# Cross-attention and FFN with an in-kernel weight quantiser: part of the scale search goes from VectorE and ScalarE to GpSimd

## The chip, the core and the metric

The kernel runs on one core of a Trainium2 chip, as one program. The metric is the device time of one launch in microseconds; of several runs the median counts. The core's engines each work through their own queue of instructions in order and meet only at semaphores: TensorE (PE) for matrix products, VectorE (DVE), ScalarE (ACT), GpSimd (POOL), and SyncE (SP), which issues most of the transfers.

## What is computed

Input X is 8 batches of 256 rows and 256 columns. Layer 0 is a small cross-attention to 64 context rows and an FFN whose weights are rounded to a 4 bit format; layer 1 is the part of interest here: an attention with 16 query heads, 4 key heads and rotary embedding, over 64 context keys and 256 own keys, and then an FFN whose weights `w_fc` and `w_proj` are quantised in blocks of 64 by a search over 16 scales:

```python
for s in SHRINKS:                     # 16 values, 0.4 to 1.0
    scale = base * s                  # base = max |w| of the block / 15
    deq = clip(round(wb / scale), -15, 15) * scale
    err = sum((deq - wb) ** 2)        # over the block of 64
    upd = err < best_err
    best_err, best_scale = where(upd, err, best_err), where(upd, scale, best_scale)
...
q, k = rope(rms_norm(x @ wq)), rope(rms_norm(x @ wk))
attn = softmax(q @ concat(k_ctx, k).T + masks);  x = x + (attn @ concat(v_ctx, v)) @ wo
x = x + relu(layernorm(x) @ w_fc_q.T) ** 2 @ w_proj_q.T
```

The search needs only the weights, so the kernel does it beside the attention, in pieces.

## The kernel before

The weights lie in SBUF as magnitudes `mag`, 128 partitions by 4096, already divided by the block's base. One **search unit** is one of the 16 scales on one of 8 pieces of 512 columns. It has four operations: `round` (ACT writes `near`, an 8 bit number, that is 15 less the clipped and rounded magnitude), `distance` (DVE, line 105: `off` = minus mag over shrink, less near), `square` (ACT, line 112, in place, with the scale and a bias folded in) and `total` (DVE, line 118: the sum over each block of 64 into `err`). The first eight scales (64 units) are done in the first part of the program, the other eight (units 0 to 63 of the object named "c") in the attention of layer 1.

That attention is a pipeline of 64 pairs of heads. Each engine has a loop `for s in range(FIRST, CUT)` with one pair of heads a step, FIRST = -8, CUT = 50, and behind it an order written out by hand for the last pairs, mixed with the start of the FFN. There is no planner: what stands in the code is the order in the queue. An operation in the loop is called with an offset, such as `maxima(s + 4, 0)`, and does nothing where its number is outside 0 to 63. A head goes through: `score` (PE, into one of three PSUM banks), `maxima` (DVE), `biases` (POOL, L2531, two columns), `exps` (ACT, L2208), `inverses` (DVE), `highs` (ACT, L2221) and `rests` (DVE, L2741), which split the probabilities into two bf16 parts, then a transposing transfer and the product with the values. Besides, each step prepares one block of queries and keys: products on PE, squares on ACT, rope on DVE, and on POOL the additions `rotate_q` (L2466, 128x512) and `turned_k` (L2500, 128x128), the norm (`means`, `roots`, `scales`, L2474, L2483, L2492) and the key parts (L2508, L2516, L2522). `turn_q` (PE) transposes the rotated queries.

In the loop the unit worked on is n = s + 8 (`EARLY = 8`): ACT does its round and, later in the same step, its square; DVE does its distance after `rests(s + 3, 1)` and before `maxima(s + 4, 1)`; its total follows one step later. So n and s are both even or both odd. POOL's loop is written two pairs behind in its count: its `biases(s + 2, 0)` belongs to the pair whose maxima DVE takes at its own `maxima(s + 4, 0)`. POOL's step s + 2 runs beside DVE's step s. Every eighth step DVE adds the finished attention of a batch to X (L2753), before the total.

Of the kernel before, what the change touches and what calls it, by code (L numbers as in the profile page):

```python
# [23 lines left out]
ALU = mybir.AluOpType  # L24
# [6 lines left out]
TT = S // P  # L31
# [36 lines left out]
class Search:  # L68
# [53 lines left out]
    def choose(self, dve, link):  # L122
# [9 lines left out]
        link(nc.vector.tensor_reduce(sb["best"][:], cand.rearrange("p i k -> p k i"), AX, ALU.min))  # L132

# [1565 lines left out]
def block_cd(nc, dr, sb, out):  # L1699


    with ExitStack() as ctx:
# [56 lines left out]
        mean_done, root_done, k_turned, k_normed = (sem(x) for x in ("mean_done", "root_done", "k_turned", "k_normed"))  # L1759
# [68 lines left out]
        find = Search(nc, sb, sem, "c", NB)  # L1828
# [5 lines left out]
        EARLY, LOADED = 8, STEPS - 4  # L1834

# [17 lines left out]
        def _(pe):  # L1853
# [11 lines left out]
            @within  # L1865
            def project_q(m):
                g, B, t = unit_of(m)
                part(pe, q_squared, m)
                part(pe, q_roped, m)
                w = [sb[k][:, :, g * REP * HD:(g + 1) * REP * HD] for k in ("wq_hi", "wq_lo")]  # L1870
                three(p_q[:].rearrange("p a d -> p (a d)"), xT(B, t), w).then_inc(q_out, 1)

            @within
            def project_kv(m):
                g, B, t = unit_of(m)
                part(pe, kv_act, m)
# [14 lines left out]
            def score(p, i):  # L1891
# [3 lines left out]
                pe.wait_ge(xq_lo, unit_at(g, b, 1) + 1)  # L1895
                for t in range(TT):
                    pe.wait_ge(k_moved[t], 16 * (NG * b + g + 1))
# [275 lines left out]
        def _(act):  # L2173
# [10 lines left out]
            def square_k(m):  # L2184
                g, B, t = unit_of(m)
                act.wait_ge(kv_out, m + 1)
                part(act, q_scaled, m - 1)
# [5 lines left out]
            @within  # L2193
            def turn_q(m):
                g, B, t = unit_of(m)
                act.wait_ge(xq_out, m + 1)

                part(act, scored, head(B - 1, 2 * g + 2, 0))
                nc.scalar.copy(qT_hi[:, REP * g:REP * (g + 1), t * P:(t + 1) * P], p_xq[:]).then_inc(xq_hi, 1)  # L2199
# [26 lines left out]
            def values(p):  # L2226
                b, j = p // NP, p % NP
                act.wait_ge(o_out, NP * b + j + 1)

                part(act, wo_done, NP * b + j - 1)  # L2230
# [40 lines left out]
            for s in range(FIRST, CUT):  # L2271
# [8 lines left out]
                find_square(s + EARLY)  # L2280
# [178 lines left out]
        def _(pool):  # L2459
# [10 lines left out]
            def means(m):  # L2470
# [4 lines left out]
                                        ).then_inc(mean_done, 1)  # L2475

            @within
            def roots(m):
                t = m % 2
                pool.wait_ge(mean_done, m + 1)  # L2480
# [3 lines left out]
                                        ).then_inc(root_done, 1)  # L2484

            @within
            def scales(m):
                g, B, t = unit_of(m)
                pool.wait_ge(root_done, m + 1)
# [13 lines left out]
            def normed_k(m):  # L2503
                t = m % 2
                pool.wait_ge(k_turned, m + 1)
                pool.wait_ge(root_done, m + 1)
# [19 lines left out]
            def biases(p, i):  # L2526
# [5 lines left out]
                                        ).then_inc(bias_done, 1)  # L2532

# [148 lines left out]
        def _(dve):  # L2682
# [196 lines left out]
            for s in range(FIRST, CUT):  # L2879
# [7 lines left out]
                find_total(s - 1 + EARLY)  # L2887
# [3 lines left out]
                find_distance(s + EARLY)  # L2891
# [362 lines left out]
```

## Time and profile before

| what | us |
|---|---|
| median of 3 runs (856.14 to 857.28) | 856.97 |
| the profiled execution | 855.05 |
| its span, first to last instruction | 853.2 |
| DVE busy / ACT busy / PE busy / POOL busy | 771.1 / 715.5 / 710.3 / 448.7 |

The 1.9 us between span and execution lie outside the first and last instruction. From the slices of the page one reads the stages: the first part up to about 250 us, the attention of layer 1 up to about 750 us, with DVE and ACT at 9 tenths and more in every slice between 280 and 650 us, and the FFN behind it. A busy time counts an instruction from its record's start to its end, and on DVE and ACT one record begins before the one ahead of it has ended. What an instruction costs its engine's queue is therefore the distance from its start to the next start, which is less than its own duration.

### The profile page before, as it was taken

Reading aid. Unit: us, or ns where it says so; the run is one execution under the profiler, and the core shown is the slowest. Engines: PE = TensorE matmul, PEld = TensorE weight load, DVE = VectorE, ACT = ScalarE, POOL = GpSimd, SP = SyncE. Lnnn points to the kernel's source line nnn. Section 1 sums busy time; section 2 is a strip of 40 time slices with the busy share of each in tenths; the row PEclk is TensorE's granted clock in tenths of the full one; section 3 lists DMA queues with packets and bytes.
Section 4 is the critical chain, followed back from the end, with each engine's and each line's share of the span. In section 5 each row is a group of like instructions: output and inputs, shape, how many; then the busy total and the mean of one; then the engine's idle time right before and its main releaser. Section 6 shows DMA issues by size and latency. Waiting matters only on the chain. (4 is left out here: it accounts for less than half of the span.)

```text
span 853.2 us, 19486 instructions
## 1 busy us (share of the span) xinstructions
PE 710.3 (83%) x5912; PEld 515.1 (60%) x5980; DVE 771.1 (90%) x1808; ACT 715.5 (84%) x2233; POOL 448.7 (53%) x876
## 2 busy tenths in 40 slices
PE   2774796886616799999999999999999878789997
PEld 2333574655204577777777777777776566657665
DVE  4799888998889999999999999999999799997664
ACT  2564799999977999999999999999999787765542
POOL 4712552455308666666666666665666556455200
PEclk9977898898859999999999999999999999999999
DMA  9412000002180354554444455545453525530001
GB/s 247 182 50 99 1 1 1 2 1 99 28 169 11 75 83 86 85 85 86 81 83 80 75 85 81 84 83 85 85 85 57 87 58 95 126 75 26 1 25 50
DMA packets 175687, 61.78 MB, mean 72 GB/s; under 512 B 155616, under 2 KB 173280, under 8 KB 175328
## 3 DMA queue, kind: packets, MB, share of 16 engines
q1 hardware_dynamic: 172656, 57.78, 34.2%
q10 hardware_dynamic: 2928, 2.75, 1.2%
q8 instruction: 49, 0.80, 0.4%
q14 instruction: 54, 0.44, 0.2%
HBM read 16.46 MB, written 2.10 MB: 22 GB/s over the span
## 5 line engine op out<-in xcount | busy, mean ns | idle before, releaser
L2208 ACT ACTIVATE c_p_s<-c_p_s,c_nbias,c_qrms 128x192 f32<-128x192 f32 (+1 forms) x256 | 206.9, 1072 | 12.7 <-POOL c_nbias L2531 12.6
L2221 ACT ACTIVATE c_parts<-c_p_s,c_rinv 128x192 bf16<-128x192 f32 (+1 forms) x256 | 159.6, 1003 | 3.0 <-DVE c_rinv L2732 2.8
L2208 ACT ACTIVATION_READ_ACCUMULATOR c_p_s<-c_p_s,c_nbias,c_qrms 128x1 f32 x256 | 161.0, 737 | 0.0
L112 ACT ACTIVATE off<-off,back 128x512 f32<-128x512 f32 x128 | 128.8, 1031 | 1.6 <-DVE off L105 1.6
L98 ACT ACTIVATE near<-mag,fifteen 128x512 uint8<-128x512 f32 x128 | 127.6, 1020 | 1.3 <-PEq L137 1.3
L2741 DVE SCALAR_TENSOR_TENSOR c_parts<-c_p_s,c_rinv,c_parts 128x192 bf16<-128x192 f32 (+1 forms) x256 | 110.9, 476 | 3.9 <-ACT c_parts L2221 3.9
L2180 ACT ACTIVATE c_junk<-c_p_q 128x128 bf16<-128x128 f32 x256 | 102.9, 836 | 7.3 <-PE c_p_q L1858 7.3
L1907 PE MATMUL c_p_s<-c_kT,c_qT_hi 128*128 128x128 bf16 (+1 forms) x512 | 100.0, 247 | 0.0
L2180 ACT ACTIVATION_READ_ACCUMULATOR c_junk<-c_p_q 128x1 f32 x256 | 96.8, 764 | 0.0
L2531 POOL TENSOR_TENSOR c_nbias<-c_smax,c_qrms 128x2 f32<-128x2 f32 x128 | 26.0, 203 | 132.9 <-DVE c_smax L2723 132.5
L2723 DVE TENSOR_REDUCE c_smax<-c_p_s 128x1 f32<-128x192 f32 (+1 forms) x256 | 95.3, 415 | 0.0
L105 DVE SCALAR_TENSOR_TENSOR off<-mag,near 128x512 f32<-128x512 f32 x128 | 89.2, 708 | 1.1 <-ACT near L98 1.1
L118 DVE TENSOR_REDUCE err<-off 128x8 f32<-128x512 f32 x128 | 84.4, 673 | 1.1 <-ACT off L112 1.0
L2466 POOL TENSOR_TENSOR c_rot<-c_rc,c_rs 128x512 f32<-128x512 f32 x64 | 81.8, 1278 | 6.4 <-PE c_p_xq L1887 4.2
L2483 POOL TENSOR_TENSOR c_rms<-c_mean,neghalf 128x5 f32<-128x5 f32 x64 | 75.7, 1183 | 0.7
L2231 ACT CAST vf_hi<-c_p_o 128x512 bf16<-128x512 f32 x64 | 71.8, 1121 | 3.3 <-PE c_p_o L1936 3.3
L2199 ACT CAST c_qT_hi<-c_p_xq 128x512 bf16<-128x512 f32 x64 | 71.5, 1118 | 2.0 <-PE c_p_xq L1887 2.0
L1954 PE MATMUL c_p_y<-wo_hi,vf_hi 128*128 128x256 bf16 x256 | 70.1, 274 | 3.3 <-DVE vf_lo L2759 3.3
L1858 PE MATMUL c_p_q<-wq_lo,xT_hi 128*128 128x512 bf16 x127 | 49.1, 387 | 25.9 <-PEq L137 20.8
L1954 PE MATMUL c_p_y<-wo_hi,vf_lo 128*128 128x256 bf16 x256 | 70.2, 274 | 0.0
L1954 PE MATMUL c_p_y<-wo_lo,vf_hi 128*128 128x256 bf16 x256 | 70.1, 274 | 0.0
L1905 PE MATMUL c_p_s<-kcT_hi,c_qT_hi 128*128 128x64 bf16 x256 | 49.3, 192 | 23.8 <-DVE c_parts L2741 15.3
(253 smaller groups left out, 2704.0 us busy)
## 6 DMA issues: line engine op xcount, KB each, us to landing
X<-in_x ACTq DMA_DIRECT2D x4, 512.0 KB, 11.4
vc<-in_wq SPq DMA_DIRECT2D x1, 2048.0 KB, 7.6
vc<-in_wo SPq DMA_DIRECT2D x1, 2048.0 KB, 7.7
vc<-a_zero SPq DMA_DIRECT2D x2, 1024.0 KB, 9.2
c_pT<-c_parts SPq DMA_TRANSPOSE x128, 3.3
out<-X SPq DMA_DIRECT2D x8, 256.0 KB, 2.3
vc<-in_up SPq DMA_DIRECT2D x2, 512.0 KB, 8.8
vc<-in_down SPq DMA_DIRECT2D x2, 512.0 KB, 13.0
```

Of the source, the lines that this page charges most:

```text
L98: self.nc.scalar.activation(self.near(n), self.mag(u), ACT.Relu, bias=self.sb["fifteen"][:, 0:1], scale=-float(INVERSES[self.first + b])). ...
L105: self.nc.vector.scalar_tensor_tensor(self.off(n), self.mag(u), -float(INVERSES[self.first + b]), self.near(n), ALU.mult, ALU.subtract).th ...
L112: self.nc.scalar.activation(self.off(n), self.off(n), ACT.Square, bias=self.sb["back"][:, x:x + 1], scale=float(SHRINKS[x])).then_inc(self ...
L118: self.nc.vector.tensor_reduce(self.sb["err"][:, self.first + b, u * self.CB:(u + 1) * self.CB], self.off(n).rearrange("p (a b) -> p a b", ...
L1907: last = nc.tensor.matmul(own, q[x], k[y], start=False, stop=m == 2, skip_group_check=True)
L1954: last = nc.tensor.matmul(p_y[:, t, :], o[x], w[y], start=j == 0 and i == 0 and t == 0 and n == 0, stop=h == NH - 1 and n == 2, skip_group ...
L2180: last = nc.scalar.activation(junk[:, r], p_q[:, r, :], ACT.Square, accum_out=ssq[:, t, r:r + 1])
L2208: last = nc.scalar.activation(s, s, ACT.Exp, bias=nbias[:, n % 4, t:t + 1], scale=qrms[:, 2 * j + i, t:t + 1], accum_out=rsum[:, n % 4, t: ...
L2221: last = nc.scalar.activation(parts[:, j % 2, i, at], p_s[n % 3][:, at], ACT.Copy, scale=rinv[:, n % 4, t:t + 1])
L2466: nc.gpsimd.tensor_tensor(rot[:, t, 0:REP], rc[:, 0:REP], rs[:, 0:REP], ALU.add).then_inc(q_rotated, 1)
L2723: last = nc.vector.tensor_reduce(smax[:, n % 4, t:t + 1], p_s[n % 3][:, OFF[t]:OFF[t] + ROW[t]], AX, ALU.max, negate=True)
L2741: last = nc.vector.scalar_tensor_tensor(parts[:, j % 2, i, ALL + OFF[t]:ALL + OFF[t] + ROW[t]], p_s[n % 3][:, at], rinv[:, n % 4, t:t + 1] ...
```

## The change

**The search.** A class `LateSearch` takes the place of `Search` for the second half of the units. Its odd units below 52 are called late: 1, 3, ... 51, which are 26 of 64. Their distance and square go to POOL, as three operations: `late_shrink` (off = near times shrink less 15 times shrink, from 8 bit to fp32), `late_distance` (off = off + mag) and `late_square` (off = off times off). DVE no longer does the distance of a late unit, ACT no longer its square; ACT still rounds it and DVE still totals it, two steps later than before. The buffers `near` and `off` are given out by a table, so that late units have two of the four and two of the three.

**The waits.** Some waits that program order already grants are gone (PE, ACT), and two semaphores of the norm become one.

```diff
+    LAST, RINGS = 52, 55
+            self.near_of[n] = n % 4 if n >= self.RINGS else 2 + n // 2 % 2 if late else made % 2
+            self.off_of[n] = n % 3 if n >= self.RINGS else 1 + n // 2 % 2 if late else 0
+    def is_late(self, n):
+        return n % 2 == 1 and n < self.LAST
+    def late_shrink(self, pool, b, u):
+        n = self.UNITS * b + u
+        shrink = float(SHRINKS[self.first + b])
+        pool.wait_ge(self.rounded, n + 1)
+        if self.off_before[n] is not None:
+            pool.wait_ge(self.summed, self.total_at[self.off_before[n]])
+        self.nc.gpsimd.tensor_scalar(self.off(n), self.near(n), shrink, -float(np.float32(15.0 * shrink)),
+                                     ALU.mult, ALU.add).then_inc(self.late_made, 1)
+    def late_distance(self, pool, b, u):
+        n = self.UNITS * b + u
+        pool.wait_ge(self.late_made, 3 * (n // 2) + 1)
+        self.nc.gpsimd.tensor_tensor(self.off(n), self.off(n), self.mag(u), ALU.add).then_inc(self.late_made, 1)
+    def late_square(self, pool, b, u):
+        n = self.UNITS * b + u
+        pool.wait_ge(self.late_made, 3 * (n // 2) + 2)
+        self.nc.gpsimd.tensor_tensor(self.off(n), self.off(n), self.off(n), ALU.mult).then_inc(self.late_made, 1)
+    def total(self, dve, b, u):
+        n = self.UNITS * b + u
+        if self.is_late(n):
+            dve.wait_ge(self.late_made, 3 * (n // 2) + 3)
+        else:
+            dve.wait_ge(self.squared, self.made_at[n])
...
+        find = LateSearch(nc, sb, sem, "c", NB, EARLY)
...
             def project_q(m):
-                part(pe, q_squared, m)
                 part(pe, q_roped, m)
             def project_kv(m):
-                part(pe, kv_act, m)
                 part(pe, kv_dve, m)
             def score(p, i):
-                pe.wait_ge(xq_lo, unit_at(g, b, 1) + 1)
-                for t in range(TT):
-                    pe.wait_ge(k_moved[t], 16 * (NG * b + g + 1))
+                if h % REP == 0:
+                    pe.wait_ge(xq_lo, unit_at(g, b, 1) + 1)
+                    for t in range(TT):
+                        pe.wait_ge(k_moved[t], 16 * (NG * b + g + 1))
             def square_k(m):
-                part(act, q_scaled, m - 1)
             def turn_q(m):
-                part(act, scored, head(B - 1, 2 * g + 2, 0))
             def values(p):
-                part(act, wo_done, NP * b + j - 1)
...
# ACT's loop
-                find_square(s + EARLY)
+                if not find.is_late(s + EARLY):
+                    find_square(s + EARLY)
# POOL's loop
                 biases(s + 2, 0)
                 rotate_q(s + 5)
+                if find.is_late(s - 3 + EARLY):
+                    find_shrink(s - 3 + EARLY)
+                    find_late(s - 3 + EARLY)
+                if find.is_late(s - 4 + EARLY):
+                    find_late_square(s - 4 + EARLY)
                 biases(s + 2, 1)
# DVE's loop
-                find_total(s - 1 + EARLY)
+                if not find.is_late(s - 1 + EARLY):
+                    find_total(s - 1 + EARLY)
+                if find.is_late(s - 3 + EARLY):
+                    find_total(s - 3 + EARLY)
                 rests(s + 3, 0)
                 turn_q(s + 6)
                 rests(s + 3, 1)
-                find_distance(s + EARLY)
+                if not find.is_late(s + EARLY):
+                    find_distance(s + EARLY)
                 maxima(s + 4, 1)
```

On POOL, in the middle of the loop, one step before the change, from the first bias to the next first bias (`c_nbias` is the bias, `c_rot` the rotation of queries or keys, `c_rms` the norm):

```order
L2531 TENSOR_TENSOR c_nbias<-c_smax,c_qrms 128x2
L2466 TENSOR_TENSOR c_rot<-c_rc,c_rs 128x512
L2531 TENSOR_TENSOR c_nbias<-c_smax,c_qrms 128x2
L2500 TENSOR_TENSOR c_rot<-c_rc,c_rs 128x128
L2492 TENSOR_SCALAR c_qrms<-c_rms 128x4
L2508 TENSOR_SCALAR c_kn<-c_rot,c_rms 128x128
L2516 CAST c_k_parts<-c_kn 128x128
L2474 TENSOR_SCALAR c_mean<-c_ssq 128x5
L2522 TENSOR_TENSOR c_k_parts<-c_kn,c_k_parts 128x128
L2483 TENSOR_TENSOR c_rms<-c_mean,neghalf 128x5
```

The same engine and place after the change, in a step with an even count, from `c_rms` to the key rotation (L2618 is now the bias, L2553 the query rotation, L2587 the key rotation):

```order
L2570 TENSOR_TENSOR c_rms<-c_mean,neghalf 128x5
L2618 TENSOR_TENSOR c_nbias<-c_smax,c_qrms 128x2
L2553 TENSOR_TENSOR c_rot<-c_rc,c_rs 128x512
L203 TENSOR_SCALAR off<-near 128x512
L209 TENSOR_TENSOR off<-off,mag 128x512
L2618 TENSOR_TENSOR c_nbias<-c_smax,c_qrms 128x2
L2587 TENSOR_TENSOR c_rot<-c_rc,c_rs 128x128
```

Shrink and distance of a late unit stand between the query rotation and the second bias. In the next step, with an odd count, its square (L214) stands at the same place alone.

On DVE after the change, the end of a step with an odd count and the following step with an even count up to its second maximum (L222 is the total, L2845 the rests, L2827 the maxima, L2863 and L2818 the low parts of values and queries, L187 the distance):

```order
L222 TENSOR_REDUCE err<-off 128x8
L2845 SCALAR_TENSOR_TENSOR c_parts<-c_p_s,c_rinv,c_parts 128x192
L2845 SCALAR_TENSOR_TENSOR c_parts<-c_p_s,c_rinv,c_parts 128x320
L2818 TENSOR_TENSOR c_qT_lo<-c_p_xq,c_qT_hi 128x4x128
L2845 SCALAR_TENSOR_TENSOR c_parts<-c_p_s,c_rinv,c_parts 128x192
L2845 SCALAR_TENSOR_TENSOR c_parts<-c_p_s,c_rinv,c_parts 128x320
L2827 TENSOR_REDUCE c_smax<-c_p_s 128x1 x2
...
L2845 SCALAR_TENSOR_TENSOR c_parts<-c_p_s,c_rinv,c_parts 128x192
L2845 SCALAR_TENSOR_TENSOR c_parts<-c_p_s,c_rinv,c_parts 128x320
L187 SCALAR_TENSOR_TENSOR off<-mag,near 128x512
L2827 TENSOR_REDUCE c_smax<-c_p_s 128x1 x2
```

The distance is gone from the odd step and stays, at its old place, in the even one. There is still one total in each step. DVE's even steps run beside POOL's even steps, the ones that hold shrink and late distance.

## Rows read from the trace of the kernel before

**Rows 1.** Page, part 1: busy us, share of the span and count of each engine.
```profile
PE 710.3 (83%) x5912; PEld 515.1 (60%) x5980; DVE 771.1 (90%) x1808; ACT 715.5 (84%) x2233; POOL 448.7 (53%) x876
```

**Rows 2.** Busy time by stretch: length, PE, PEld, DVE, ACT, POOL, PE clock, DMA.
```profile
300.00:650.00 350.00, 336.40 (x3207) 257.03 (x3251) 350.00 (x917) 350.00 (x1298) 221.34 (x479) 1.00 0.48 83
```

**Rows 3.** Timeline of DVE, one even step: start us, us, engine, line, operation, tiles.
```profile
483.47 0.68 DVE L105 SCALAR_TENSOR_TENSOR off<-mag,near 128x512 f32<-128x512 f32 x1
484.07 0.75 DVE L2723 TENSOR_REDUCE c_smax<-c_p_s 128x1 f32<-128x192 f32 x2
...
487.18 0.75 DVE L2723 TENSOR_REDUCE c_smax<-c_p_s 128x1 f32<-128x192 f32 x2
...
490.67 0.68 DVE L105 SCALAR_TENSOR_TENSOR off<-mag,near 128x512 f32<-128x512 f32 x1
```

**Rows 4.** Groups of DVE from 300 to 650 us, shapes apart: count, busy, mean ns.
```profile
L105 DVE SCALAR_TENSOR_TENSOR off<-mag,near 128x512 f32<-128x512 f32 x48 | 32.7, 682 | 0.0
...
L2753 DVE TENSOR_TENSOR X<-c_p_y,X 128x512 f32<-128x512 f32 x6 | 4.0, 671 | 0.0
```

**Rows 5.** Timeline of ACT, same step.
```profile
485.14 1.19 ACT L112 ACTIVATE off<-off,back 128x512 f32<-128x512 f32 x1
485.76 0.94 ACT L2208 ACTIVATE c_p_s<-c_p_s,c_nbias,c_qrms 128x192 f32<-128x192 f32 x1
```

**Rows 6.** Timeline of POOL, same step, in brackets the idle time before.
```profile
484.90 0.20 POOL L2531 TENSOR_TENSOR c_nbias<-c_smax,c_qrms 128x2 f32<-128x2 f32 x1 [2.15 <-DVE c_smax L2723]
485.05 0.45 POOL L2500 TENSOR_TENSOR c_rot<-c_rc,c_rs 128x128 f32<-128x128 f32 x1
...
485.88 0.37 POOL L2508 TENSOR_SCALAR c_kn<-c_rot,c_rms 128x128 f32<-128x128 f32 x1
486.32 0.29 POOL L2516 CAST c_k_parts<-c_kn 128x128 bf16<-128x128 f32 x1
...
488.51 0.19 POOL L2531 TENSOR_TENSOR c_nbias<-c_smax,c_qrms 128x2 f32<-128x2 f32 x1
488.66 1.27 POOL L2466 TENSOR_TENSOR c_rot<-c_rc,c_rs 128x512 f32<-128x512 f32 x1
```

**Rows 7.** Groups of POOL over the whole trace, shapes apart.
```profile
L2466 POOL TENSOR_TENSOR c_rot<-c_rc,c_rs 128x512 f32<-128x512 f32 x64 | 81.8, 1278 | 6.4 <-PE c_p_xq L1887 4.2 <-DVE c_rs L2690 2.1
...
L1129 POOL TENSOR_SCALAR drop<-keep 128x512 f32<-128x512 f32 x1 | 0.6, 619 | 0.1
L1127 POOL CAST keep<-a_mask 128x512 f32<-128x512 uint8 x1 | 0.6, 611 | 4.0 <-DMA a_mask<-in_mask 4.0
```

**Rows 8.** Timeline of DVE, two of its first distances in the attention.
```profile
256.65 1.31 DVE L105 SCALAR_TENSOR_TENSOR off<-mag,near 128x512 f32<-128x512 f32 x1
...
261.35 1.76 DVE L105 SCALAR_TENSOR_TENSOR off<-mag,near 128x512 f32<-128x512 f32 x1
```

**Rows 9.** Timeline of POOL at those two places.
```profile
256.14 1.27 POOL L2466 TENSOR_TENSOR c_rot<-c_rc,c_rs 128x512 f32<-128x512 f32 x1
257.37 0.91 POOL L2500 TENSOR_TENSOR c_rot<-c_rc,c_rs 128x128 f32<-128x128 f32 x1
...
261.30 1.26 POOL L2466 TENSOR_TENSOR c_rot<-c_rc,c_rs 128x512 f32<-128x512 f32 x1
```

**Rows 10.** A step with the addition to X: the distance on DVE.
```profile
476.28 0.68 DVE L105 SCALAR_TENSOR_TENSOR off<-mag,near 128x512 f32<-128x512 f32 x1
```

**Rows 11.** The same step: the rotation on POOL.
```profile
473.64 1.27 POOL L2466 TENSOR_TENSOR c_rot<-c_rc,c_rs 128x512 f32<-128x512 f32 x1
```

**Rows 12.** Waits from 300 to 650 us: who for whom, us in total, times, longest.
```profile
POOL c_nbias L2531 <- DVE c_smax L2723: 108.3, 48, 2.8
...
PE c_p_s L1905 <- DVE c_parts L2741: 5.6, 16, 0.8
```

**Rows 13.** Busy time by stretch while the attention fills up.
```profile
256.00:271.40 15.40, 10.39 (x81) 6.52 (x81) 13.78 (x28) 10.60 (x47) 14.17 (x27) 1.00 0.05 11
```

**Rows 14.** Timeline of POOL: its first wait for a maximum after that.
```profile
273.95 0.20 POOL L2531 TENSOR_TENSOR c_nbias<-c_smax,c_qrms 128x2 f32<-128x2 f32 x1 [1.29 <-DVE c_smax L2723]
```

More of the change, by code:

```diff
@@ L1758, in block_cd @@
         o_out, o_hi, o_lo, wo_done, y_added = (sem(x) for x in ("o_out", "o_hi", "o_lo", "wo_done", "y_added"))
-        mean_done, root_done, k_turned, k_normed = (sem(x) for x in ("mean_done", "root_done", "k_turned", "k_normed"))
+        rms_made, k_turned, k_normed = (sem(x) for x in ("rms_made", "k_turned", "k_normed"))
         GT = 4
@@ L1826, in w_raw @@
             return raw[2 * c // NCH][:, c % (NCH // 2) * CH:(c % (NCH // 2) + 1) * CH]
-        find = Search(nc, sb, sem, "c", NB)
         block = ctx.enter_context(nc.Block())
@@ L2474, in means @@
                 nc.gpsimd.tensor_scalar(mean[:, t], ssq[:, t], 1.0 / HD, RMS_EPS, ALU.mult, ALU.add
-                                        ).then_inc(mean_done, 1)
+                                        ).then_inc(rms_made, 1)
             @within
@@ L2479, in roots @@
                 t = m % 2
-                pool.wait_ge(mean_done, m + 1)
+                pool.wait_ge(rms_made, 2 * m + 1)
                 part(pool, k_rest, m - 1)
@@ L2483, in roots @@
                 nc.gpsimd.tensor_tensor(rms[:, t], mean[:, t], sb["neghalf"][:, 0:REP + 1], ALU.pow
-                                        ).then_inc(root_done, 1)
+                                        ).then_inc(rms_made, 1)
             @within
@@ L2488, in scales @@
                 g, B, t = unit_of(m)
-                pool.wait_ge(root_done, m + 1)
+                pool.wait_ge(rms_made, 2 * m + 2)
                 part(pool, exp_done, head(B - 1, 2 * g + 2, 0))
@@ L2505, in normed_k @@
                 pool.wait_ge(k_turned, m + 1)
-                pool.wait_ge(root_done, m + 1)
+                pool.wait_ge(rms_made, 2 * m + 2)
                 part(pool, k_rest, m - 1)
@@ L2532, in biases, with find_shrink, find_late, find_late_square @@
                                         ).then_inc(bias_done, 1)
+            @within
+            def find_shrink(n):
+                find.late_shrink(pool, n // find.UNITS, n % find.UNITS)
+            @within
+            def find_late(n):
+                find.late_distance(pool, n // find.UNITS, n % find.UNITS)
+            @within
+            def find_late_square(n):
+                find.late_square(pool, n // find.UNITS, n % find.UNITS)
             def deviation(i):
```

47 lines of the change are left out of this document (added).

## The prediction, made before the changed kernel had been run

> **What bounds the kernel now.** I read the page's busy times first [rows 1]: DVE leads with 90% of the span, ACT and PE follow close, POOL is at 53%. Then the stretch from 300 to 650 us, the steady part of the attention [rows 2]: DVE and ACT are covered by records for all of its 350.00 us, PE for 336.40 us. Records overlap on DVE and ACT, so this doesn't say which one is the bound. The timeline does. From one distance to the next DVE takes 490.67 - 483.47 = 7.20 us [rows 3], and each instruction there starts before the record ahead of it ends: no hole is left. In the same step POOL sits idle for 2.15 us before its second bias, and what it waits for is DVE's maximum [rows 6]; in 48 steps this is 108.3 us [rows 12]. On PE the scores wait for DVE's rests for 5.6 us in all [rows 12]. ACT has a little air: the second bias of the step ends at 485.10 and its exponential starts only at 485.76 [rows 5, 6], so a bias up to 0.66 us late costs nothing. DVE sets the pace, ACT is a hair behind, PE could save at most 350 - 336.4 = 13.6 us in this stretch.
>
> **What is taken away.** A distance costs DVE's queue 484.07 - 483.47 = 0.60 us [rows 3]. Of the 26 late units, units 5 to 51 are in the part where DVE is full: 24 x 0.60 = 14.4 us. Units 1 and 3 are done while the pipeline fills, where I count nothing. A square costs ACT 485.76 - 485.14 = 0.62 us [rows 5]; ACT loses 24 of those as well, so it stays just below DVE and doesn't become the bound. A little more comes back: 350 us over 48 steps is 7.29 us a step [rows 2, 4], against 7.20 in the step shown. Six additions to X at some 0.60 explain 3.6 of the 4.3 us [rows 4]; the rest is DVE waiting for ACT, which goes as ACT is relieved. I take 1 us for it (0 to 2).
>
> **What POOL takes on.** No row shows the shrink itself. The nearest are an operation with two immediates on 128x512 fp32, 619 ns, and a conversion of 128x512 from 8 bit to fp32, 611 ns [rows 7]. The shrink is both at once, so I take 0.62 us; the bounds are 0.6 and 1.27, the two-input addition of that size [rows 6]. Late distance and late square are such two-input operations: 1.27 us each. An operation that waits for the result of the one before it starts 0.07 us after that one's end (485.88 + 0.37 = 486.25, then 486.32) [rows 6]; one that doesn't starts 0.04 before it. Between second bias and first bias POOL needs 488.51 - 484.90 = 3.61 us, then 1.42 until the rotation ends [rows 6]. So a pair of steps costs POOL 2 x 5.03 + (0.58 + 0.07 + 1.27) + 1.24 = 13.2 us, and DVE's pair would be 14.4 - 0.6 = 13.8. POOL has room. By its sum alone the change would pay.
>
> **Where it lands.** The place of the late distance decides. The distance that stays on DVE reads two tensors in SBUF, `mag` and `near`, and rows 8 and 9 show what happens when POOL is busy with a two-input operation then. At 261.30 POOL starts a rotation, at 261.35 DVE a distance: POOL takes its normal 1.26, DVE takes 1.76 instead of 0.68. At 256.14 a rotation runs until 257.41; the distance of 256.65 takes 1.31. In both cases the distance ends 0.55 us after POOL's operation does, as if it had begun when POOL let go. It works the other way too: POOL's addition at 257.37 takes 0.91 instead of 0.45 [rows 6, 9], because the distance was in front. So the two exclude each other, and the later one waits out the other. In the steady part the distance falls just into POOL's idle 2.15 us, 0.74 us after the rotation's end (488.66 + 1.27 = 489.93, against 490.67) [rows 3, 6], and costs nothing.
>
> The Trainium skill has this as a rule: "SBUF — State Buffer", section "Who interferes with whom", says that a VectorE instruction with two SBUF inputs contends with a GpSimd instruction that reads SBUF, and that the one that issues first blocks the other altogether. The trace agrees, by the 1.76 us at 261.35. The rule speaks against this change.
>
> The change fills that hole in every even step, the steps in which DVE still has a distance. Shrink: 489.89 to 490.51. Late distance: starts at 490.51 + 0.07 = 490.58 to 490.59, ends at 491.86. DVE's distance arrives at 490.67, 0.08 to 0.09 us after the late distance has begun. At 0.05 us DVE lost [rows 8, 9], so it loses here: it ends at 491.86 + 0.55 = 492.41 instead of 491.35, which is 1.06 us more. What is queued behind it on DVE is the second maximum, for which POOL's bias and ACT's exponential wait, so the step is longer by that amount. The bias is then ready at once, so POOL is in phase with DVE again at the next step, and the same meeting repeats. In the odd steps the square (two-input too) meets no distance and costs nothing.
>
> Even units from 8 to 52 are 23 meetings. Five of these steps (units 16, 24, 32, 40, 48) have the addition to X, which puts the distance later against POOL: the rotation ends at 474.91, the late distance would run until 474.91 + 0.66 + 1.27 = 476.84, the distance arrives at 476.28 and would end at 477.39 instead of 476.96 [rows 10, 11]: 0.43 us. Sum: 18 x 1.06 + 5 x 0.43 = 21.2 us lost. The lower bound is 0.1 a meeting (1.8 + 0.5 us), if DVE comes first; then POOL's late distance waits instead and ends some 1.14 us after DVE's (by 0.32 after the end for an operation of 0.45 us [rows 8, 9]), at 492.49, and the bias is 0.4 us late, inside ACT's 0.66.
>
> **The fill.** From 256 to 271.4 us POOL is busy for 14.17 of 15.40 us [rows 13] and doesn't wait for a maximum until 273.95, where it waits 1.29 [rows 14]. Unit 1 adds 1.92 and 1.24 there, unit 3 adds 1.92 into that gap, 0.63 too much: 3.8 us, less the 0.46 us that the distance of unit 1 cost POOL at 257.37. DVE is busy for 13.78 of the same 15.40 us and gets lighter, so not all of the 3.3 need reach the end. Bounds 0 and 3.4; I take 2.5.
>
> **The waits left out.** All of them were granted when reached, and PE and ACT are not the bound: 0, with 0 to 1 us gained in the last 200 us, where PE sets the chain.
>
> **Sum.** 21.2 - 14.4 - 1 + 2.5 = +8.3 us. The profiled execution was 855.05 us (span 853.2 and 1.9 around it), so 863.4; it lay 1.9 us under the median of the runs, 856.97, which gives **865.3 us**.
>
> **Rivals.**
> *The distance comes first (faster).* The mechanism is the same exclusion with the other winner. It needs the late distance to start no earlier than about the distance does, so a shrink that takes 0.08 to 0.1 us more than 0.62. Then 18 meetings cost at most 0.1, the five of the additions 0.43, and PE, which is then near its own floor, some 1 us: -14.4 - 1 + 1.8 + 2.2 + 1 + 2.5 = -7.9, **849 us**. For it: the margin is only 0.09 us, and no row shows an 8 bit shrink. Against it: both nearest rows say 0.61 to 0.62.
>
> The Trainium skill gives this rival a figure: "GPSIMD Engine Reference", section "3.1 Elementwise — side-by-side cycle accounting", has 512 elements in a tight loop at 768 ns. By it the shrink would end at 490.66 and the distance would win. No run here shows the shrink, and the 611 ns of the conversion are below that figure, so I hold to the rows.
>
> *Some steps lose and some don't.* A lost meeting or an addition to X shifts the phase, and the two alternate. Between the sums above: **853 to 860 us**. For it: steps differ by 0.1 us already (7.29 against 7.20). Against it: every even step starts from the same point, the bias right behind the maximum.
>
> *No exclusion matters and the fill costs nothing.* -14.4 - 1 = -15.4, cut to 13.6 by PE: **843 us**. Against it stand rows 8 and 9.
>
> **Chances.** Forecast 0.56; distance first 0.22; mixed 0.16; full gain 0.06. A change under 0.2% (1.7 us) can't be told from none; of the mixed case 0.06 lies above that on the fast side, 0.06 within it, 0.04 on the slow side. Faster: 0.22 + 0.06 + 0.06 = 0.34; within 0.06; slower 0.56 + 0.04 = 0.60. The likeliest case by itself spans 860 (fill free, fewer meetings lost) to 870 (each odd step held up a little by ACT or PE). The range has to reach the first rival: 848 to 870.
>
> **What would show it.** In the changed profile: the group of the distance in the steady part splits by nothing but its mean; at about 1.7 us instead of 0.68 the forecast holds, at 0.68 to 0.8 the rival does, and then late distances of about 1.9 us instead of 1.27 stand on POOL. The shrink's duration decides it: 0.62 or over 0.7. Distance to distance on DVE, two steps, should be 14.9 us instead of 14.4. POOL's wait for the maximum should shrink but not vanish. If the late distance were longer and the bias more than 0.66 us late, ACT would show idle time ahead of its exponential; I expect none. The prediction is wrong if a two-input operation on POOL overlaps a distance with both at normal length.

## The result and the profile after

| | median, us | lowest to highest | runs |
|---|---|---|---|
| before | 856.56 | 855.69 to 857.28 | 4 |
| after | 848.63 | 847.75 to 849.92 | 4 |

The ratio is 0.9915, 95% interval 0.9903 to 0.9927: 7.3 us faster (6.3 to 8.3); the two medians lie 7.9 us apart. The forecast was 865.3 us and slower. What happened is the rival "the distance comes first", which was priced at 849 us. The profiled execution's span went from 853.2 to 845.9 us.

The page of the kernel after, to be laid beside [rows 1]:

```profile
span 845.9 us, 19016 instructions
PE 705.9 (83%) x5912; PEld 518.1 (61%) x5980; DVE 755.6 (89%) x1782; ACT 699.6 (83%) x2207; POOL 530.5 (63%) x954
```

The stretch from 300 to 650 us, columns as in [rows 2]:

```profile
300.00:650.00 350.00, 340.40 (x3313) 266.44 (x3361) 349.88 (x923) 348.42 (x1316) 302.79 (x563) 1.00 0.49 85
```

And the line of the distance, with its lowest, middle and highest duration in ns, which answers to [rows 4]:

```profile
L187 DVE SCALAR_TENSOR_TENSOR off<-mag,near x26: 676/686/1295, 301.9 to 634.2; 128x512 f32<-128x512 f32 x26
```

POOL carries 302.79 us of the 350 instead of 221.34, DVE is still covered throughout, and the middle distance takes 0.69 us, not the 1.7 that I expected. So the meeting in the even step was not lost. The timeline of an ordinary even step, DVE first, then POOL, is to be laid beside [rows 3, 6]:

```profile
483.75 0.68 DVE L2818 TENSOR_TENSOR c_qT_lo<-c_p_xq,c_qT_hi 128x512 bf16<-128x512 f32 x1
484.35 0.87 DVE L2845 SCALAR_TENSOR_TENSOR c_parts<-c_p_s,c_rinv,c_parts 128x192 bf16<-128x192 f32 x2
485.13 0.68 DVE L187 SCALAR_TENSOR_TENSOR off<-mag,near 128x512 f32<-128x512 f32 x1
485.73 0.75 DVE L2827 TENSOR_REDUCE c_smax<-c_p_s 128x1 f32<-128x192 f32 x2
...
483.12 1.27 POOL L2553 TENSOR_TENSOR c_rot<-c_rc,c_rs 128x512 f32<-128x512 f32 x1
484.48 0.62 POOL L203 TENSOR_SCALAR off<-near 128x512 f32<-128x512 uint8 x1
485.19 1.76 POOL L209 TENSOR_TENSOR off<-off,mag 128x512 f32<-128x512 f32 x1
486.91 0.19 POOL L2618 TENSOR_TENSOR c_nbias<-c_smax,c_qrms 128x2 f32<-128x2 f32 x1
```

DVE's distance starts at 485.13 and takes its plain 0.68; POOL's late distance starts some 0.05 us later (0.04 to 0.06 in the ordinary even steps) and takes 1.76 instead of 1.27. The exclusion is there as foretold, with the other winner, and the rival's price for it is right: the late distance ends at 486.95, which is 1.14 after the distance's 485.81. The price falls on POOL, whose wait for the maximum shrank from 108.3 us in 48 steps [rows 12] to 19.2 in the stretch 300 to 640, so an ordinary pair of steps does not pay for it. Two of the 18 ordinary meetings were different. The first, at 301.90, met the end of the shrink and took 0.84. In the one at 343.58 POOL's record starts first, by 13 ns, and DVE won all the same:

```profile
343.57 1.82 POOL L209 TENSOR_TENSOR off<-off,mag 128x512 f32<-128x512 f32 x1
...
343.58 0.68 DVE L187 SCALAR_TENSOR_TENSOR off<-mag,near 128x512 f32<-128x512 f32 x1
```

The next distance on DVE is 13.78 us on (two steps; before 490.67 + 7.19 - 483.47 = 14.39, by [rows 3] and the next one at 497.86). That is 0.61 less for one distance off DVE (0.60 forecast) and one square off ACT (0.62); the gain fits either, and no run takes away only one of the two.

In the five steps with the addition to X the meeting is lost. POOL's late distance at 470.21 is in front of the one on DVE at 470.75, which takes 1.28:

```profile
469.50 0.62 POOL L203 TENSOR_SCALAR off<-near 128x512 f32<-128x512 uint8 x1
470.21 1.27 POOL L209 TENSOR_TENSOR off<-off,mag 128x512 f32<-128x512 f32 x1
...
470.75 1.28 DVE L187 SCALAR_TENSOR_TENSOR off<-mag,near 128x512 f32<-128x512 f32 x1
```

The chain of waits of the kernel after shows the same from above. Among its 195 longest pieces these are distances (start, length, what). Up to 618 us the distance stands in it five times, each 56.3 us behind the last, that is every eighth step; the sixth is a meeting with unit 51's square.

```profile
358.14 1.21 DVE off L187
414.40 1.29 DVE off L187
470.75 1.28 DVE off L187
527.07 1.29 DVE off L187
583.42 1.29 DVE off L187
618.79 1.16 DVE off L187
```

Where the 7.3 us come from, by the start of the same unit's distance in both profiles:

```profile
300.50 0.68 DVE L105 SCALAR_TENSOR_TENSOR off<-mag,near 128x512 f32<-128x512 f32 x1
621.89 0.68 DVE L105 SCALAR_TENSOR_TENSOR off<-mag,near 128x512 f32<-128x512 f32 x1
```

```profile
301.90 0.84 DVE L187 SCALAR_TENSOR_TENSOR off<-mag,near 128x512 f32<-128x512 f32 x1
611.60 0.68 DVE L187 SCALAR_TENSOR_TENSOR off<-mag,near 128x512 f32<-128x512 f32 x1
```

Unit 8 comes 1.4 us later (the fill). From unit 8 to unit 52 it is 309.70 us instead of 321.39: 11.7 gained. By terms: 22 odd units times 0.60 = 13.2, less 5 x 0.60 = 3.0 for the add steps and 0.2 for the meeting at 301.90, which leaves 1.7. I put that down to DVE's waits for ACT, as in the forecast; no run shows it by itself. Behind unit 52 the kernel gives 3.0 back (1.4 - 11.7 + 3.0 = -7.3). Of that, 0.5 is the distance at 618.79; the rest I can't name for sure, as said under "Open".

### The profile page after: what moved, and what is told of

Same layout as the page of the kernel before. It is cut to its first block, busy times and chain, and to the rows that moved or that the text cites. A ratio compares the mean times of both kernels' runs of the same rounds, so it can differ in the third digit from the quotient of the medians.

```text
span 845.9 us, 19016 instructions
## 1 busy us (share of the span) xinstructions
PE 705.9 (83%) x5912; PEld 518.1 (61%) x5980; DVE 755.6 (89%) x1782; ACT 699.6 (83%) x2207; POOL 530.5 (63%) x954
## 4 chain that ended last, share of the span: by engine, by line
DVE 38%; PE 12%; ACT 10%; issue 6%; POOL 3%; DMA 0%; POOLq 0%; DVEq 0%; SPq 0%; ACTq 0%
DVE c_parts L2845 8%; DVE c_smax L2827 8%; DVE c_rs L2794 4%; PE c_p_s L2084 4%; ACT c_p_s L2296 3%; DVE err L222 3%; DVE vf_lo L2863 3%; DVE c_rc L2789 3%; DVE c_qT_lo L2818 3%; PE c_p_y L2100 2%; PE c_p_o L2100 2%; ACT c_parts L2309 2%; ACT c_junk L2271 2%; DVE off L187 1%; PE c_p_q L1950 1%
## 5 line engine op out<-in xcount | busy, mean ns | idle before, releaser
L2296 ACT ACTIVATE c_p_s<-c_p_s,c_nbias,c_qrms 128x192 f32<-128x192 f32 (+1 forms) x256 | 166.9, 768 | 12.8 <-POOL c_nbias L2618 12.7
L2309 ACT ACTIVATE c_parts<-c_p_s,c_rinv 128x192 bf16<-128x192 f32 (+1 forms) x256 | 131.6, 690 | 4.6 <-DVE c_rinv L2836 4.3
L2845 DVE SCALAR_TENSOR_TENSOR c_parts<-c_p_s,c_rinv,c_parts 128x192 bf16<-128x192 f32 (+1 forms) x256 | 110.8, 477 | 4.0 <-ACT c_parts L2309 3.9
L2296 ACT ACTIVATION_READ_ACCUMULATOR c_p_s<-c_p_s,c_nbias,c_qrms 128x1 f32 x256 | 107.0, 435 | 0.0
L2827 DVE TENSOR_REDUCE c_smax<-c_p_s 128x1 f32<-128x192 f32 (+1 forms) x256 | 95.4, 416 | 2.3 <-PE c_p_s L1998 2.1
L2271 ACT ACTIVATE c_junk<-c_p_q 128x128 bf16<-128x128 f32 x256 | 81.5, 502 | 10.6 <-PE c_p_q L1950 10.6
L2553 POOL TENSOR_TENSOR c_rot<-c_rc,c_rs 128x512 f32<-128x512 f32 x64 | 82.0, 1282 | 6.2 <-DVE c_rs L2794 3.5
L2271 ACT ACTIVATION_READ_ACCUMULATOR c_junk<-c_p_q 128x1 f32 x256 | 74.3, 433 | 0.0
L1998 PE MATMUL c_p_s<-c_kT,c_qT_lo 128*128 128x128 bf16 (+1 forms) x256 | 64.0, 250 | 0.0
L179 ACT ACTIVATE near<-mag,fifteen 128x512 uint8<-128x512 f32 x64 | 60.7, 953 | 1.3 <-PEq L229 1.3
L2000 PE MATMUL c_p_s<-causal,ident 128*128 128x128 bf16 x256 | 56.9, 222 | 0.0
L1998 PEld LDWEIGHTS c_p_s<-c_kT,c_qT_hi 128*128 128x128 bf16 x512 | 51.0, 100 | 4.0 <-issue 0.6
L2024 PE MATMUL c_p_o<-c_pT,vc 128*128 128x256 bf16 x384 | 52.6, 273 | 0.0
```

What stands on the lines that cost most here:

```text
L179: self.nc.scalar.activation(self.near(n), self.mag(u), ACT.Relu, bias=self.sb["fifteen"][:, 0:1], scale=-float(INVERSES[self.first + b])). ...
L1998: last = nc.tensor.matmul(own, q[x], k[y], start=False, stop=m == 2, skip_group_check=True)
L2000: nc.tensor.matmul(own[:, t * P:(t + 1) * P], sb["ident16"][:], sb["causal"][:], start=False, stop=False, skip_group_check=True)
L2271: last = nc.scalar.activation(junk[:, r], p_q[:, r, :], ACT.Square, accum_out=ssq[:, t, r:r + 1])
L2296: last = nc.scalar.activation(s, s, ACT.Exp, bias=nbias[:, n % 4, t:t + 1], scale=qrms[:, 2 * j + i, t:t + 1], accum_out=rsum[:, n % 4, t: ...
L2309: last = nc.scalar.activation(parts[:, j % 2, i, at], p_s[n % 3][:, at], ACT.Copy, scale=rinv[:, n % 4, t:t + 1])
```

## The experiments

All ratios are to the kernel before, timed in runs on the same chip. The twelve kernels ran in three groups, on three chips.

### The two halves of the change

`waits_only`: the kernel before, with only the waits left out and the two semaphores of the norm made one. `search_only`: the kernel after, with the waits of PE and ACT put back (the norm keeps its one semaphore). Part of the edit of `search_only`, against the kernel after:

```diff
 def project_q(m):
+    part(pe, q_squared, m)
     part(pe, q_roped, m)
 def project_kv(m):
+    part(pe, kv_act, m)
     part(pe, kv_dve, m)
```

> The kernel before with only the waits left out (and the two norm semaphores made one); the search stays on VectorE and ScalarE. If the waits are worth nothing, as predicted, 856.5 us, no more than 1 us from before. Rival: the waits carried part of the gain of 8 us because PE, whose busy share rose to 340.4 of 350 us, was kept back by them; then 3 us or more faster than before.

> The changed kernel with the waits of before put back. If the search alone makes the gain, 848.6 to 849.6 us. By the rival that the waits matter once DVE is lighter, 851 us or more.

Measured: 858.45 us against 858.42, ratio 1.0008 (0.9990 to 1.0027), and 850.66 us, ratio 0.9916 (0.9894 to 0.9938). The waits show no gain (by the interval, 0.9 us faster to 2.3 slower), and the search alone has the ratio of the whole change, 0.9915. Its 850.66 us lies above the 848.6 to 849.6 that I expected; the kernel before was slower in this group too (858.42), so I go by the ratio.

### Who is first decides: moving DVE's distance back

`delay_ahead` puts two short operations ahead of DVE's distance in the even steps, `delay_behind` the same two behind it, as a control.

```diff
 rests(s + 3, 1)
+if 0 <= s + EARLY < LateSearch.LAST + 1 and s % 2 == 0:
+    nc.vector.memset(pause[:, s + EARLY + 0:s + EARLY + 1], 1.0)
+    nc.vector.memset(pause[:, s + EARLY + 1:s + EARLY + 2], 1.0)
 if not find.is_late(s + EARLY):
     find_distance(s + EARLY)
```

> The changed kernel with two one-column memsets on VectorE right ahead of the distance of every even step (27 steps). In the changed kernel the distance starts 0.05 us before POOL's late distance and wins the meeting; two memsets put it some 0.1 to 0.15 us later, behind the late distance. By the theory of exclusion it now loses: distances of about 1.75 us instead of 0.68 in the 18 steps without the addition to X, so 18 x 1.0 = 18 us more than the changed kernel, some 866 to 869 us. Rival: the two engines only share a bandwidth, or the place doesn't matter; then it costs what the memsets take, 2 to 5 us.

> The control: the same two memsets, but right behind the distance, ahead of the maximum. By the theory of exclusion the distance still wins and the cost is only the memsets' own, 23 x 0.15 = 3.5 us at most: 850 to 852 us. By the rival it costs the same as with the memsets ahead of the distance.

Measured: 849.71 us, 0.9910 (0.9885 to 0.9935), and 848.63, 0.9901 (0.9878 to 0.9924). No difference, because the tool was too weak: the two memsets together moved the distance by some 0.02 us, and their records even start 0.02 us behind that of the distance ahead of which they stand in the queue. But one meeting did tip, the one at 345.00, the same unit's as the one at 343.58 of the kernel after. DVE's timeline, then POOL's:

```profile
345.00 1.79 DVE L187 SCALAR_TENSOR_TENSOR off<-mag,near 128x512 f32<-128x512 f32 x1
...
344.98 1.27 POOL L209 TENSOR_TENSOR off<-off,mag 128x512 f32<-128x512 f32 x1
```

With a start 0.02 to 0.03 us behind POOL's, the distance took 1.79, and POOL's 1.27. One row bears out the mechanism, but the time shows nothing, so I made the delay larger: a reduction of 96 columns, again with a control.

```diff
 rests(s + 3, 1)
+if 0 <= s + EARLY <= LateSearch.LAST and s % 2 == 0:
+    k = (s + EARLY) // 2
+    nc.vector.tensor_reduce(pause[:, k:k + 1], sb["ident"][:, 0:96], AX, ALU.max)
 if not find.is_late(s + EARLY):
     find_distance(s + EARLY)
```

> The memsets of the run before took no time on VectorE's queue and moved the distance by only 0.02 us, and in the one meeting in which the late distance then started 0.026 us ahead of the distance, the distance took 1.79 us. So here the delay is real: a maximum over 96 columns of a constant into one column (0.16 us) right ahead of the distance in each even step. Theory of exclusion: the late distance now starts 0.1 us before the distance and wins in the 18 ordinary meetings, distances of about 1.7 us there, 18 x 1.0 + 24 x 0.16 = 22 us more than the changed kernel: some 870 us. Rival (place doesn't matter): 4 us more, 853 us.

> Control: the same reduction right behind the distance, ahead of the maximum. Both theories: distances stay at 0.68 us in ordinary steps, 0 to 4 us more than the changed kernel, 849 to 853 us.

Measured: 865.72 us, ratio 1.0112 (1.0068 to 1.0155), and 853.31, ratio 0.9962 (0.9943 to 0.9981). The same operation costs 12.4 us more on one side of the distance than on the other. The step with it ahead, on DVE, then on POOL:

```profile
495.29 0.24 DVE L3001 TENSOR_REDUCE c_pause<-ident 128x1 f32<-128x96 f32 x1
495.45 1.71 DVE L187 SCALAR_TENSOR_TENSOR off<-mag,near 128x512 f32<-128x512 f32 x1
...
494.63 0.62 POOL L203 TENSOR_SCALAR off<-near 128x512 f32<-128x512 uint8 x1
495.34 1.27 POOL L209 TENSOR_TENSOR off<-off,mag 128x512 f32<-128x512 f32 x1
```

And the group of the distance there, from 300 to 640 us (count, busy us, mean ns):

```profile
L187 DVE SCALAR_TENSOR_TENSOR off<-mag,near 128x512 f32<-128x512 f32 x24 | 36.1, 1503 | 0.0
```

With the reduction behind, first the timeline and then the group:

```profile
488.00 0.68 DVE L187 SCALAR_TENSOR_TENSOR off<-mag,near 128x512 f32<-128x512 f32 x1
...
488.05 1.76 POOL L209 TENSOR_TENSOR off<-off,mag 128x512 f32<-128x512 f32 x1
```

```profile
L187 DVE SCALAR_TENSOR_TENSOR off<-mag,near 128x512 f32<-128x512 f32 x26 | 21.1, 812 | 0.0
```

With the reduction ahead, POOL's late distance is in front by 0.11 us and the forecast's mechanism runs in full: an ordinary pair of steps takes 14.97 us from distance to distance, against 13.94 with the reduction behind, so a lost meeting costs 1.03 (forecast 1.06). Even the add steps then take the forecast's 0.43 (distances of 1.11), not the 0.60 of the kernel after. From unit 10's distance to unit 52's the one kernel takes 314.46 us (315.76 to 630.22), the other 299.18 (317.08 to 616.26): 15.3 more, of which the filling and the tail give 2.9 back. That DVE sets the pace of the changed kernel shows too: the reduction behind, on DVE alone, makes the pair of 13.78 longer by its whole 0.16. The reductions themselves are some 4 us of the 865.7 (23 x 0.16 = 3.7; between the medians of `reduce_behind` and after, from different groups of runs, 853.31 - 848.63 = 4.7). By this estimate it would be some 861 to 862 without them, inside the 860 to 870 that I gave for the likeliest case. The kernel after lies on the fast side of an edge, with some 0.05 us to spare.

### Why POOL was later than I had it

The shrink took exactly its forecast 0.62 us, yet POOL's late distance came 0.05 behind DVE's and not 0.08 ahead of it. The shrink itself starts late: 484.48, and the rotation ahead of it ended at 484.39. One theory was that its two waits (for ACT's round and for the buffer's total) take time when it reaches them. `early_waits` takes them out of the shrink and has them ahead of the step's first bias, long before.

```diff
+if find.is_late(s - 3 + EARLY):
+    find_waits(s - 3 + EARLY)
 biases(s + 2, 0)
 rotate_q(s + 5)
```

> The changed kernel with the two waits of the shrink moved ahead of the first bias of the step. The forecast put the shrink 0.04 us before the end of the rotation, the trace of the changed kernel shows it 0.09 us behind. If the waits in front of it make that gap, it closes here, the late distance starts 0.08 us before the distance and wins, and the time goes to 865 us or more. If the gap comes from the change of operation on POOL (a one-input operation behind a two-input one; the square, two-input behind two-input, starts 0.05 us before the rotation's end), nothing moves: gap 0.09, distances 0.68, 848 to 850 us.

Measured: 848.10 us, 0.9907 (0.9874 to 0.9940). POOL's timeline, then DVE's distance:

```profile
483.62 1.27 POOL L2556 TENSOR_TENSOR c_rot<-c_rc,c_rs 128x512 f32<-128x512 f32 x1
484.97 0.62 POOL L206 TENSOR_SCALAR off<-near 128x512 f32<-128x512 uint8 x1
485.68 1.76 POOL L212 TENSOR_TENSOR off<-off,mag 128x512 f32<-128x512 f32 x1
...
485.63 0.68 DVE L187 SCALAR_TENSOR_TENSOR off<-mag,near 128x512 f32<-128x512 f32 x1
```

483.62 + 1.27 = 484.89, and the shrink starts at 484.97: the gap of 0.08 is unchanged. The waits aren't it. The next suspect is the kind of operation, and the trace of before already speaks for it. POOL's timeline of before, behind the addition that ends at 485.05 + 0.45 = 485.50 [rows 6]; the operation at 485.58 neither reads that result nor waits:

```profile
485.58 0.20 POOL L2492 TENSOR_SCALAR c_qrms<-c_rms 128x4 f32<-128x4 f32 x1
...
486.69 0.20 POOL L2474 TENSOR_SCALAR c_mean<-c_ssq 128x5 f32<-128x5 f32 x1
486.97 0.43 POOL L2522 TENSOR_TENSOR c_k_parts<-c_kn,c_k_parts 128x128 bf16<-128x128 f32 x1
487.36 1.18 POOL L2483 TENSOR_TENSOR c_rms<-c_mean,neghalf 128x5 f32<-128x5 f32 x1
```

The first starts 0.08 behind a TENSOR_TENSOR's end. The one at 486.97 starts 0.08 behind a TENSOR_SCALAR it has nothing to do with. Only the one at 487.36, a TENSOR_TENSOR right behind a TENSOR_TENSOR, starts before the other's end, by 0.04. I went through all successions on POOL from 300 to 640 us in both profiles, leaving out those with an idle wait: a TENSOR_TENSOR behind a TENSOR_TENSOR starts 0.02 to 0.05 before the end (184 pairs before), every other succession 0.06 to 0.10 behind it (235 pairs before). The square of the kernel after fits: 476.54 + 1.27 = 477.81, and it starts at 477.76, although it too has a wait of its own. This is read from the successions, and no run changes the kind of an operation alone.

```profile
476.54 1.27 POOL L2553 TENSOR_TENSOR c_rot<-c_rc,c_rs 128x512 f32<-128x512 f32 x1
477.76 1.05 POOL L214 TENSOR_TENSOR off<-off 128x512 f32<-128x512 f32 x1
```

### What the new work on POOL costs

`pool_without` leaves the three operations on POOL out: distance and square of the 26 late units are computed by nobody. The waits on their results (in ACT's round and DVE's total) are taken out or put on ACT's round instead; the edit shows only the loop.

```diff
-if find.is_late(s - 3 + EARLY):
-    find_shrink(s - 3 + EARLY)
-    find_late(s - 3 + EARLY)
-if find.is_late(s - 4 + EARLY):
-    find_late_square(s - 4 + EARLY)
```

> The changed kernel with the three operations on POOL left out: the distance and square of 26 units are computed by nobody, so VectorE's totals of those units sum stale numbers; all else is as in the changed kernel. It gives the price of POOL's part. What POOL costs the changed kernel by its trace: five meetings lost in the steps with an addition at 0.6 us, about 2.1 us in the filling, a few tenths else. By that 842.5 to 844 us, no meeting, no distance over 0.7 us after the filling. If PE is already the bound once VectorE is lighter, it stays at 847 us or more.

Measured: 842.10 us, 0.9823 (0.9797 to 0.9850). No distance from 300 us on is over 0.69:

```profile
L187 DVE SCALAR_TENSOR_TENSOR off<-mag,near x26: 677/682/689, 312.2 to 635.8; 128x512 f32<-128x512 f32 x26
```

That is the full gain of taking the work off DVE and ACT, my last rival's 843. POOL's part therefore takes 6.5 us back by the profiled spans (845.9 less 839.4), 7.9 by the ratios. By the start of the same unit's distance in both profiles, 3.6 us of it are lost by unit 8 (301.90 against 298.28), 5.8 by unit 52 (611.60 against 605.84).

### Mending the two losses

`late_from_7`: units 1, 3 and 5 stay on DVE and ACT. It asks what the fill costs. (The counts of the semaphore `late_made` shift with it; the edit shows only the choice.)

```diff
 def is_late(self, n):
-    return n % 2 == 1 and n < self.LAST
+    return n % 2 == 1 and 6 < n < self.LAST
```

> The changed kernel with units 1, 3 and 5 left on VectorE and ScalarE, so that POOL gets its first late unit when the pipeline is full. The forecast put 2.5 us on the filling. If POOL is what limits it: 2 us less than the changed kernel, 846.5 us, and the distance of unit 6 starts at 286 to 287 us instead of 288.4. If VectorE limits the filling: 848.6 us or a little more.

Measured: 845.85 us, 0.9872 (0.9848 to 0.9896), 2.8 us less than after by the medians and 3.7 by the ratios, whose intervals together leave some 2 us either way. The traces show less. Unit 6's distance on DVE, after and then here, comes 1.4 earlier, and unit 52's 1.0 (610.58 against 611.60):

```profile
288.44 0.96 DVE L187 SCALAR_TENSOR_TENSOR off<-mag,near 128x512 f32<-128x512 f32 x1
```

```profile
287.04 0.68 DVE L187 SCALAR_TENSOR_TENSOR off<-mag,near 128x512 f32<-128x512 f32 x1
```

`dist_earlier`: the distance goes ahead of the second `rests`, in every step, to win the add steps too.

```diff
-rests(s + 3, 1)
 if not find.is_late(s + EARLY):
     find_distance(s + EARLY)
+rests(s + 3, 1)
```

> The changed kernel with the distance one operation earlier on VectorE, ahead of the second rests instead of behind them. By the theory of exclusion it comes before the shrink in ordinary steps and in the shrink in the steps with the addition to X, where it waits under 0.1 us instead of 0.6: five times 0.6 us less, 845 to 846.5 us, and no distance over 0.8 us after the filling. If the five long distances of 1.21 to 1.30 us cost nothing in the end, 848 to 849 us.

Measured: 849.00 us, 0.9904 (0.9876 to 0.9932), no gain over after. The add steps were won (distances of 0.69), but in the ordinary even steps the distance now comes 0.78 us earlier (the queue time of a `rests`), about when the shrink starts. In five of them (at 331.91, then every eighth step from 402.57 to 572.40) the shrink had started 0.04 to 0.09 before it, and the distance took 1.07 to 1.12. So the shrink, with one input, blocks as well.

`dist_before_in_add_steps` does it only where the addition to X is.

```diff
+if s % NP == 0:
+    find_distance(s + EARLY)
 rests(s + 3, 1)
-if not find.is_late(s + EARLY):
+if s % NP and not find.is_late(s + EARLY):
     find_distance(s + EARLY)
```

> The changed kernel with the distance ahead of the second rests only in every eighth step, the one with the addition to X. With the distance ahead of the second rests in every step, the meeting in those steps was free (0.69 us) and others were lost instead. Here all are won: five times 0.6 us less, 845.6 us, and no distance over 0.75 us after the filling. If a freed VectorE only waits for PE there, 848 to 849 us.

Measured: 848.47 us (845.49 to 849.21), 0.9893 (0.9864 to 0.9922). Inconclusive: all five add steps were won in the profiled execution, which took 845.49, but the median doesn't set it apart from after. One ordinary meeting was lost there, the one row over 0.71 us from 300 us to unit 52:

```profile
526.38 1.81 DVE L187 SCALAR_TENSOR_TENSOR off<-mag,near 128x512 f32<-128x512 f32 x1
...
526.38 1.27 POOL L209 TENSOR_TENSOR off<-off,mag 128x512 f32<-128x512 f32 x1
```

Both start at 526.38, POOL first by 6 ns in the record. In the same profile and others, meetings in which POOL was ahead by 1 to 14 ns went to DVE. The edge is no wider than some 0.02 us, and the kernel after stands 0.05 from it, but for the meeting at 343.58, which is on it. The profile shows what the median can't: from unit 10's distance to unit 52's this kernel takes 294.60 us, after 295.75. Five won add steps less one lost ordinary meeting gained 1.1 us.

`both_mended` has both edits.

> Both of the last two together. If the two terms are real and independent: 2.1 + 3 us less than the changed kernel, 843 to 844 us, which beats it. If they aren't, 846 us or more.

Measured: 840.88 us (840.68 to 843.31), ratio 0.9821 (0.9790 to 0.9852). The span is 838.9 us. An add step on DVE and POOL, then the line of the distance:

```profile
466.77 0.68 DVE L187 SCALAR_TENSOR_TENSOR off<-mag,near 128x512 f32<-128x512 f32 x1
...
466.25 0.62 POOL L203 TENSOR_SCALAR off<-near 128x512 f32<-128x512 uint8 x1
466.95 1.63 POOL L209 TENSOR_TENSOR off<-off,mag 128x512 f32<-128x512 f32 x1
```

```profile
L187 DVE SCALAR_TENSOR_TENSOR off<-mag,near x26: 675/682/1148, 313.7 to 636.5; 128x512 f32<-128x512 f32 x26
```

In the add step the distance now starts 0.18 before POOL's late distance, and that one pays (1.63). The one at 1148 is the meeting behind unit 52. From unit 10 to unit 52 it takes 293.23 us, 2.5 less than after: that is what the five add steps were worth, against 5 x 0.60 = 3.0 by the lengths of the distances. This version beats both kernels and is as fast as `pool_without` by the times; by the profiles it is still 1.0 us behind it at unit 52 (606.89 against 605.84), and makes that up in the last part, which is open (see "Open" below). So its 23 late units are nearly free.

## Why the prediction was wrong

**The step that failed** is the sentence "An operation that waits for the result of the one before it starts 0.07 us after that one's end [...]; one that doesn't starts 0.04 before it". I had read a rule on dependence out of [rows 6], and all successions sort by the kind of operation instead. By it I let the shrink start 0.04 before the rotation's end, at 489.89; behind a TENSOR_TENSOR it starts 0.08 behind, so 490.01. The rest of that working stands: 490.01 + 0.62 + 0.08 = 490.71, against a distance at 490.67. DVE is first by 0.04, and the profile after shows 0.05. An error of 0.12 us in the start of one operation decided the 18 ordinary meetings, and with them the sign: a lost one costs 1.03 us (`reduce_ahead`), a won one nothing. What the runs show is that the winner decides the time; that the kind of operation makes the gap is read from the successions. [Rows 6] themselves hold the addition at 485.05, and the row that refutes the rule is the one behind it.

**Right in mechanism and price.** The exclusion, with the distance ending 0.55 us behind POOL's operation: in `reduce_ahead` 495.34 + 1.27 = 496.61, and the distance ends at 495.45 + 1.71 = 497.16. The shrink's 0.62. The saving: `pool_without` has 0.9823, the forecast of "full gain" 843 us, measured 842.1. The waits: 0. The fill: 2.5 forecast; unit 8 comes 1.4 us later although the distances of units 5 and 7 are off DVE (1.2 in my sum), so 2.6.

**Sizes that were off.** The add steps lose 0.60 each (1.28 less 0.68), not 0.43, because the overlap is larger: the late distance ends at 471.48, 0.73 after the distance's start at 470.75, where I had 476.84 less 476.28 = 0.56. In the phase that I had assumed, that of `reduce_ahead`, it is 0.43. The square takes 1.04 us, not 1.27. ACT's slack of 0.66 held: the bias was late by 0.4 and ACT's wait for it isn't among the waits from 300 to 640 us.

**Luck.** The rival's 849 us came out to 0.4 us partly by chance. From unit 8 to unit 52 its terms give -13.2 - 1 + 1.8 + 2.2 + 1 = -9.2, and the profile has -11.7: the 18 won meetings cost 0.2 and not 1.8, and PE's 1 us doesn't show. The tail's 3.0 us, which no term had, made up for it.

**One sign of being wrong came up.** I had named "a two-input operation on POOL overlaps a distance with both at normal length". The power of the norm, two inputs of 128x5, does so. In the kernel after, POOL first, then DVE:

```profile
272.13 1.18 POOL L2570 TENSOR_TENSOR c_rms<-c_mean,neghalf 128x5 f32<-128x5 f32 x1
...
272.84 0.68 DVE L187 SCALAR_TENSOR_TENSOR off<-mag,near 128x512 f32<-128x512 f32 x1
```

They overlap by 0.47 us and neither is longer; before, the distance at 266.01 does the same. Where the distance came first by 0.02 us (`dist_earlier`, at 652.10), the power took 1.71 instead of 1.18. So an operation ahead of the distance does not block it for the whole of its record in every case: those of 128x512 do here, this small one did not.

**The chances.** I gave the rival 0.22 and wrote that "the margin is only 0.09 us". A winner-takes-all meeting decided by 0.09 us, worked out from gaps of 0.04 and 0.07 that I had sorted by one guess, was worth nearer even chances than 0.56 to 0.22.

By an estimate from the Trainium skill's figure in "GPSIMD Engine Reference", section "3.1 Elementwise — side-by-side cycle accounting", 768 ns for 512 elements, the distance would have been first. It was first, but not for that reason: the shrink measured 0.62 us.

**Open.** From unit 52 to the end the kernel after is 3.0 us longer than before, of which the lost meeting at 618.79 explains 0.5. By pair 56's first maximum 1.2 of the 3.0 are there, the other 1.8 come behind it. The stretch from pair 56's first maximum to the last one takes 56.3 us before and 58.1 after, and 56.2 to 58.1 over the profiles of all kernels here, with no pattern that I could tie to the change: `waits_only`, with no search on POOL, has 57.6, `both_mended` 56.2.

## What to carry over

Where a DVE operation with two SBUF inputs may meet a POOL operation, work out both starts to 0.05 us; when they lie within 0.1 us of each other, treat the winner as a coin and make the placement robust instead, as the add steps' edit did with 0.18 us. Before using a rule on gaps between instructions, sort all successions in the trace by kind of operation and by dependence, not two examples. And price the filling of a pipeline and its irregular steps by themselves: of the 5.8 us that POOL's part cost up to unit 52, the two edits of `both_mended` got 4.7 back, 2.2 of it by unit 10 and 2.5 in the five add steps.

## What the runs showed that I had not expected

- POOL: a TENSOR_TENSOR right behind a TENSOR_TENSOR starts 0.02 to 0.05 us before the other's end; every other succession has a gap of 0.06 to 0.10, dependent (the late distance behind its shrink, 0.08) or not. A dependent pair of two TENSOR_TENSOR doesn't occur in a row.
- The exclusion between the distance and a POOL operation of 128x512 is decided within 0.02 us. POOL ahead by 26 ns and, once each, by 8 and 6 ns won; in eight other meetings ahead by 1 to 14 ns it lost; ahead by 0.04 and more it won always, behind it lost always. The Trainium skill's "Issue order, not op shape, decides who blocks" ("SBUF — State Buffer", section "Who interferes with whom") agrees for these, as far as a record's start shows who issued first; the power of 128x5, ahead by 0.71 us, did not block.
- A TENSOR_TENSOR on POOL of 128x512 fp32 with one tensor as both inputs takes 1.04 us, with two different ones 1.27.
- The one-input shrink blocks DVE's two-input distance too (1.07 to 1.12 us instead of 0.68).
- Two one-column memsets on DVE together moved the next operation by 0.02 us; a reduction of 96 columns moved it by 0.16.
